# Convolution chunks multiplied raw, with the weights as the stationary operand

**Profiler page.** One profiled execution on the slowest core, in us unless ns is written; L12 is line 12 of the kernel. 1 busy time (PEld: TensorE's weight loads), 2 busy tenths in 40 slices (PEclk: granted clock), 3 DMA queues, 4 the chain that ended last, 5 costly groups with the idle time before them and its releaser, 6 DMA issues.

```text
span 315.3 us, 4824 instructions; the slowest of 8 cores (295.4 to 315.3 us)
## 1 busy us (share of the span) xinstructions
PE 302.4 (96%) x1742; PEld 212.2 (67%) x1742; DVE 232.1 (74%) x436; ACT 191.8 (61%) x310; POOL 67.3 (21%) x65
## 2 busy tenths in 40 slices
PE   7899997899999999999999999999999999989995
PEld 7445644766586877666768686566866769878874
DVE  4687866875989595968697765859968765588761
ACT  6458679759866654878455566757362765744310
POOL 4801102322070202320232230223225110000001
PEclk9999999888888888888888888889999999999999
DMA  5996998983598684633867475296961549440000
GB/s 121 322 347 189 306 324 303 352 341 135 188 323 286 229 310 162 236 137 131 290 245 266 153 249 185 95 323 243 336 211 51 174 182 305 170 166 2 0 2 33
DMA packets 11743, 66.41 MB, mean 211 GB/s; under 512 B 1928, under 2 KB 2824, under 8 KB 4936
## 3 DMA queue, kind: packets, MB, share of 16 engines
q1 hardware_dynamic: 11432, 66.11, 61.0%
q10 hardware_dynamic: 288, 0.00, 0.0%
HBM read 65.58 MB, written 0.52 MB: 210 GB/s over the span
## 4 chain that ended last, share of the span: by engine, by line
PE 85%; DVE 4%; ACT 3%; DMA 3%; issue 3%; SPq 0%; DVEq 0%; ACTq 0%
PE project L943 31%; PE out_sum L943 20%; PE transposed L916 10%; PE project L949 10%; PE mixed L1020 6%; DMA ring<-w_in_dram 3%; PE decay_logs L1008 2%; PE decay_logs L1149 2%; PE project L1176 1%; ACT high L464 1%; DVE conv L762 1%; DVE low L308 1%; PE out_sum L949 1%; ACT decay L533 1%; ACT conv L507 0%
## 5 line engine op out<-in xcount | busy, mean ns | idle before, releaser
L308 DVE TENSOR_TENSOR low<-ring,high 128x2048 fp32r<-128x2048 f32 (+1 forms) x36 | 76.9, 2155 | 7.0 <-ACT high L464 3.7
L943 PE MATMUL out_sum<-ring,gm 128*128 128x512 f32 x128 | 65.5, 660 | 0.0
L464 ACT ACTIVATE high<-ring 128x2048 fp32r<-128x2048 f32 (+1 forms) x31 | 56.5, 1826 | 2.0 <-DMA ring<-wq_dram 1.2
L943 PE MATMUL project<-high,xh 128*128 128x512 f32 (+1 forms) x128 | 55.0, 430 | 0.7 <-ACT xh L464 0.7
L762 DVE SCALAR_TENSOR_TENSOR conv<-transposed,cw,conv 128x127 f32<-128x127 f32 (+2 forms) x192 | 50.5, 339 | 3.2 <-ACT conv L507 3.2
L943 PE MATMUL project<-low,xh 128*128 128x512 f32 (+1 forms) x128 | 52.5, 410 | 0.0
L431 POOL TENSOR_TENSOR xch<-hsT,dtT 128x512 f32<-128x512 f32 x16 | 19.0, 1188 | 153.0 <-ACT hsT L464 153.0
L943 PEld LDWEIGHTS out_sum<-ring,gm 128*128 128x128 f32 x128 | 26.0, 210 | 27.4 <-issue 26.8
L943 PE MATMUL project<-ring,xT 128*128 128x512 f32 x88 | 42.3, 623 | 1.4 <-DMA ring<-w_in_dram 1.4
L784 DVE TENSOR_TENSOR gm<-transposed,nw 128x512 f32<-128x512 f32 x16 | 11.1, 691 | 38.3 <-PE transposed L916 38.3
L949 PE MATMUL project<-high,xl 128*128 128x512 f32 (+1 forms) x128 | 36.3, 410 | 0.0
(11 more groups left out here) (158 smaller groups left out, 407.9 us busy)
## 6 DMA issues: line engine op xcount, KB each, us to landing
ring<-w_in_dram SPq DMA_DIRECT2D x36, 1024.0 KB, 9.3
ring<-w_out_dram SPq DMA_DIRECT2D x16, 1024.0 KB, 7.0
ring<-wq_dram SPq DMA_DIRECT2D x4, 768.0 KB, 5.6
ring<-wo_dram SPq DMA_DIRECT2D x4, 768.0 KB, 9.4
ring<-w_ffn_dram SPq DMA_DIRECT2D x1, 1024.0 KB, 6.1
ring<-wk_dram SPq DMA_DIRECT2D x1, 768.0 KB, 5.7
ring<-wv_dram SPq DMA_DIRECT2D x1, 768.0 KB, 6.0
ring<-lora_dram SPq DMA_DIRECT2D x1, 512.0 KB, 9.3
```

The lines of the kernel that those rows point to most:

```text
L308: subtract(lo, raw, hi.bitcast(F32), ALU.subtract).then_inc(s_low, 1)
L464: nc.scalar.activation(dst, src, ACT.Copy, **kw).then_inc(done, 1)
L943: ins = mm(dst, x, w, start=start and k == 0, stop=stop and not lows and k == len(terms) - 1)
```

**Starting point.**

| what | value |
|---|---|
| time, median of 3 runs | 319.04 us (318.75 to 319.14) |
| the profiled execution's own time | 317.12 us |
| its span on the slowest core (core 0) | 315.3 us |
| spans of the 8 cores | 315.3, 314.9, 295.6, 297.1, 297.0, 299.3, 297.5, 295.4 us |
| mean granted TensorE clock of the 8 cores | 0.905, 0.903, 1.000, 1.000, 0.993, 0.994, 0.998, 1.000 |
| busy on core 0: TensorE, weight loads | 302.4 us (96%), 212.2 us |
| busy on core 0: VectorE, ScalarE, GpSimd | 232.1 (74%), 191.8 (61%), 67.3 us (21%) |
| moved from and to memory | 66.41 MB, mean 211 GB/s |

**Task.**

```python
x = x + mamba(layernorm(x));  x = x + cross_attention(layernorm(x), ctx);  x = x + ffn_and_lora(layernorm(x))

def mamba(x):                                    # x: 128 rows, 512 wide
    proj = x @ in_proj_w.T                       # gate 8192 | hs 8192, B 1024, C 1024 | dt 128
    hBC = silu(depthwise_causal_conv(proj[hs, B, C], 4 taps) + conv_b)   # along the rows
    Y = for each of 128 heads: (C B^T * decay * mask) @ (hs * dt) + hs * D
    g = Y * silu(gate);  group-wise RMS norm;  * norm_w
    return g @ out_proj_w.T
```

**Patch.** All 20 chunks of hs, B and C are multiplied raw, with 128x128 pieces of the weights as the stationary operand and x (transposed, 128 columns) moving: 16 products per chunk. The result has channels on partitions, so the copy to `pre` and the transposes back go, as do the high and low parts of these chunks. An hs product goes to bank PJ[0] (hs 1 to T0 and hs 2 to T1), gate products to PJ[1]. The ring slot of such a chunk is free once its product is done. B 1 and C 1 are projected after the gate of their turn.

```diff
-SPLIT = {"hs": "act", "gate": "act", "B": "act", "C": "act", "wk": "act", ...}
-SPLITS = [c for c in CHUNKS if c[0] in SPLIT and c not in START + [("gate", 0), ("hs", 1), ("hs", 2), ("gate", 1)] + [("hs", 3)] + [("hs", t + 3) for t in range(2, NB - 3, BURST)]]
+SPLIT = {"gate": "act", "wk": "act", "wv": "act", "wq": "act", "wo": "vector", "ffn": "vector"}
+SPLITS = [c for c in CHUNKS if c[0] in SPLIT and c not in [("gate", 0), ("gate", 1)]]
...
         def unit_bank(kind, i):
-            return T0 if kind == "hs" else (Y if kind == "B" else OUT) if i == 0 else T1
+            if kind == "hs":
+                return {1: T0, 2: T1}.get(i, PJ[0])
+            return (Y if kind == "B" else OUT) if i == 0 else T1
...
-            def rows(kind, i):
-                n, u = order(kind, i), unit(kind, i)
-                act.wait_ge(s_used, done(kind, i))
-                if u >= 2:
-                    act.wait_ge(s_preT, u - 1)
-                copy(pre[:, u % 2], PJ[n % 2][:, :], s_pj)
-
             def first_tap(kind, i):
-                act.wait_ge(s_preT, u + 1)
+                act.wait_ge(s_used, done(kind, i))
...
-            def project(kind, i, between=None):
-                n = order(kind, i)
-                if n >= 2:
-                    pe.wait_ge(s_pj, n - 1)
-                product(PJ[n % 2][:, :], xT, xh, xl, (kind, i), CH, s_used, between=between)
-
-            def rows_transposed(kind, i):
...
-                transposes(unit_bank(kind, i), pieces(pre[:, u % 2], CPT, 128), s_preT)
+            def gate_product(t, between=None):
+                if t:
+                    pe.wait_ge(s_pj, t)
+                product(PJ[1][:, :], xT, xh, xl, ("gate", t), CH, s_used, between=between)
+
+            def conv_product(kind, i, between=None):
+                if (kind, i) == ("B", 0):
+                    pe.wait_ge(s_z, 1)
+                elif kind != "hs" and i:
+                    pe.wait_ge(s_hsTe, next(t for t in range(NB) if (kind, i) in extra(t)) + 2)
+                elif (kind, i) == ("hs", 1):
+                    pe.wait_ge(s_xl, 1)
+                elif (kind, i) == ("hs", 2):
+                    pe.wait_ge(s_hsTe, 1)
+                elif kind == "hs" and i:
+                    pe.wait_ge(s_conv, convolved("hs", i - 1 if i > 3 else 0))
+                w, dst = loaded(kind, i), unit_bank(kind, i)
+                for c in range(CPT):
+                    for k in range(KT):
+                        cols = slice(k * CH + c * 128, k * CH + (c + 1) * 128)
+                        ins = mm(dst[:, c * S:(c + 1) * S], w[:, cols], xT[:, k, :], start=k == 0, stop=k == KT - 1)
+                    if between is not None and c == CPT // 2 - 1:
+                        between()
+                ins.then_inc(s_used, 1)
...
             def g_transposed(t):
                 pe.wait_ge(s_g, t + 1)
-                pe.wait_ge(s_conv, 12 * unit("hs", min(t + 2, NB - 1)) + 12)
-                if t == NB - 1:
+                if t:
                     pe.wait_ge(s_gm, t)
+                else:
+                    pe.wait_ge(s_conv, convolved("hs", 1))
                 transposes(T0, pieces(g, CPT, 128), s_gT)
```

More of the change, by code:

```diff
@@ L49, in schedule @@
 def schedule():
-    project, units, chunks, uses = [], [], [], []
+    units, chunks, uses = [], [], []
     def add(kind, i, unit):
-        project.append((kind, i))
         chunks.append((kind, i))
@@ L66, in schedule @@
             add("hs", t + 2, True)
-        for kind, i in extra(t):
-            add(kind, i, True)
         if t >= 1:
@@ L74, in schedule @@
             chunks.append(("out", t - 1))
+        for kind, i in extra(t):
+            add(kind, i, True)
     wq, wo = [("wq", kv) for kv in range(XKV)], [("wo", kv) for kv in range(XKV)]
@@ L77, in schedule @@
     uses += [("out", NB - 1), ("wk", 0)] + wq[:3] + [("wv", 0), wq[3]] + wo + [("lora", 0), ("ffn", 0)]
-    return project, units, chunks, uses
+    return units, chunks, uses
 def extra(t):
@@ L87 @@
 START = [("hs", 0), ("B", 0), ("C", 0)]
-PROJECT, UNITS, CHUNKS, USES = schedule()
-SPLIT = {"hs": "act", "gate": "act", "B": "act", "C": "act", "wk": "act", "wv": "act", "wq": "act", "wo": "vector", "ffn": "vector"}
-SPLITS = [c for c in CHUNKS if c[0] in SPLIT and c not in START + [("gate", 0), ("hs", 1), ("hs", 2), ("gate", 1)] + [("hs", 3)] + [("hs", t + 3) for t in range(2, NB - 3, BURST)]]
+UNITS, CHUNKS, USES = schedule()
+SPLIT = {"gate": "act", "wk": "act", "wv": "act", "wq": "act", "wo": "vector", "ffn": "vector"}
+SPLITS = [c for c in CHUNKS if c[0] in SPLIT and c not in [("gate", 0), ("gate", 1)]]
 def high_done(kind, i):
@@ L185, in decoder_layer @@
             decay = sb1("decay", [128, DECAYS, HB, S])
-            pre = sb1("pre", [128, 2, CH])
             conv = sb1("conv", [128, 2, CPT, S])
@@ L245, in decoder_layer @@
         s_cum, s_seg = sem("cum_stored"), sem("seg_loaded")
-        s_pj = sem("projection_read")
-        s_preT, s_tap, s_conv, s_silu = sem("rows_transposed"), sem("first_tap"), sem("tap_added"), sem("conv_silu")
+        s_pj = sem("gate_read")
+        s_tap, s_conv, s_silu = sem("first_tap"), sem("tap_added"), sem("conv_silu")
         s_cb, s_cbm = sem("cb_product"), sem("cb_masked")
@@ L264, in unit @@
             return UNITS.index((kind, i))
-        def order(kind, i):
-            return PROJECT.index((kind, i))
         def done(kind, i):
@@ L320, in unit_bank, with convolved @@
         def unit_bank(kind, i):
-            return T0 if kind == "hs" else (Y if kind == "B" else OUT) if i == 0 else T1
+            if kind == "hs":
+                return {1: T0, 2: T1}.get(i, PJ[0])
+            return (Y if kind == "B" else OUT) if i == 0 else T1
         def q_bank(kv):
             return PJ[0 if kv == 1 else 1]
+        def convolved(kind, i):
+            return 12 * unit(kind, i) + 12
         def cb_bank(n):
@@ L516, in gate @@
             def gate(t):
-                n = order("gate", t)
                 act.wait_ge(s_used, done("gate", t))
@@ L520, in gate @@
                     act.wait_ge(s_g, t)
-                nc.scalar.activation(sg[:, :], PJ[n % 2][:, :], ACT.Silu).then_inc(s_pj, 1)
+                nc.scalar.activation(sg[:, :], PJ[1][:, :], ACT.Silu).then_inc(s_pj, 1)
             def hs_rows(t):
@@ L544, in kq_ready @@
                 copy(dst, src[0:XD, :].rearrange("p (h s) -> p h s", s=S), s_kqTe)
-            rows("hs", 0)
             act.wait_ge(s_par, 32)
             first_tap("hs", 0)
-            rows("B", 0)
             first_tap("B", 0)
@@ L552, in _ @@
             copy(dtT[:, :].rearrange("p (u k j) -> p k u j", k=4, j=4), T1[:, 0:NH].rearrange("p (k u j) -> p k u j", k=4, j=4), s_dtT)
-            rows("C", 0)
+            first_tap("C", 0)
             silu("hs", 0)
-            first_tap("C", 0)
-            rows("hs", 1)
+            first_tap("hs", 1)
             silu("B", 0)
             hs_rows(0)
-            first_tap("hs", 1)
             silu("C", 0)
@@ L562, in _ @@
             decays(0)
-            rows("hs", 2)
             decays(1)
@@ L576, in _ @@
                         first_tap(kind, i)
[L577 to L582, removed]
                 for b in late[1:2]:
                     decays(b)
-                for kind, i in extra(t + 1):
-                    take(kind, i)
-                if late and ahead:
+                if ahead:
                     first_tap("hs", t + 2)
@@ L590, in _ @@
                     decays(b)
-                if t < NB - 1:
-                    take("out", t)
                 if t == NB - 2:
@@ L595, in _ @@
                     copy(ch[:, :, :], tiles(T1[:, :]), s_ch2)
-                    take("out", NB - 1)
                 if t == NB - 1:
                     take("wk", 0)
[L599 to L602, removed]
                 for b in late[3:]:
@@ L818, in _ @@
                     taps(kind, i)
-                if t:
-                    take_l("hs", t + 3)
                 dve.wait_ge(s_y, t + 1)
@@ L826, in _ @@
                 dve.wait_ge(s_y1, t + 1)
-                dve.wait_ge(s_pj, order("gate", t) + 1)
+                dve.wait_ge(s_pj, t + 1)
                 if t:
@@ L835, in _ @@
                     taps("hs", t + 2)
[L836 to L841, removed]
                 if t == NB - 1:
@@ L955, in normed @@
                 transposes(T0, pieces(xn, KT, 128), s_xnT)
-            def project(kind, i, between=None):
-                n = order(kind, i)
-                if n >= 2:
-                    pe.wait_ge(s_pj, n - 1)
-                product(PJ[n % 2][:, :], xT, xh, xl, (kind, i), CH, s_used, between=between)
-            def rows_transposed(kind, i):
[L964 to L973, removed]
+            def gate_product(t, between=None):
[4 more added lines that the diff above has]
+                if (kind, i) == ("B", 0):
                     pe.wait_ge(s_z, 1)
-                if kind != "hs" and i:
+                elif kind != "hs" and i:
```

(32 more changed lines are left out.)

**After the run.** Run time went down by 7.2%.

The changed kernel took 297.07 us (median; 295.35, 295.35, 298.79 and one of 317.03) against 319.09 us for the kernel before (318.75 to 321.61, 4 runs). The ratio is 0.928, with an interval of 0.918 to 0.937; it leaves out the 317.03 us run, in which two cores stood at a mean granted clock of 0.905, while in the other three every core's was 0.992 or more. The four of the kernel before are all over 318 us. So most of the difference can only be understood through the granted clock.

A forecast was written before the change was run, and what follows sets the result against it. TensorE was taken to bound the kernel, so its time per hs, B or C chunk counts. Its own work gave -0.9 us and fewer waits -2.6 us, in sum -3.5 us: 315.5 us, range 309 to 321 us.

The forecast's parts named there:

- The step that failed: Core 0 at 0.81 clock: nine split chunks lose 0.41 us each, three raw gain 0.65 us each; +1.7 us.
- TensorE's price of the new form: hs, B, C products: 32 passes take about 4.24 us, from B-by-C's 8 passes in 1.06 us.
- The balance of split and raw chunks: At 0.81 clock, a split chunk (3.83 us before) loses 0.41 us, a raw one (4.89 us) gains 0.65 us.
- the six chunks of the start: Before the 0.81 stretch, six raw chunks lose four transposes each, 8 taking 0.87 us: -2.6 us.
- The two split chunks after the stretch at 0.81: After the low-clock stretch, two formerly split chunks come out about even.
- The sum at full clock: Whole kernel: -0.9 - 2.6 = -3.5 us, giving 315.5 us; TensorE's terms were mostly priced at 0.81 clock.
- -0.9 for TensorE's own work: Whole kernel, TensorE alone: +1.7 us in the 0.81 stretch, -2.6 us before it, about even after.
- about 2 us between 40 and 60 us: At 40 to 60 us TensorE, busy 17.02 of 20 us behind ScalarE and VectorE, gets about 2 us back.
- about half a microsecond for transposes that wait for a copy: Transposes no longer wait for a copy: half a microsecond or so gained.
- the relief of ScalarE and VectorE: ScalarE loses 20 copies and 11 roundings, VectorE 11 subtractions; most of it is off the path.
- The way to a slower end: Nothing back at 40-60 us, and low-clock price for all 20 chunks or 5% dearer loads (+4 us): about 322 us; slower 0.24.
- The ring left room: Chunks hold ring slots until their product is done; the transfer engines' 0.55 share at 120 to 140 us leaves room.

**Why the prediction was wrong.**

**The step that failed** is the one that priced TensorE's work "in the stretch where core 0 is granted 0.81 of the clock" as if the changed kernel would have the same stretch: a change of the granted clock was put at nothing, and no reason was given. The forecast was 315.5 us, 309 to 321; measured were 297.07 us. The main cause of the measured outcome is the granted clock: of the 22 us it made some 17, the change's own gain at full clock 4.6. The kernel before had cores at 0.81 in 36 of 37 runs (317 to 332 us, as far as their core clocks are known), the changed kernel in 6 of 18, and its other twelve took 295.4 to 299.1 us. The profile before showed the size of what was at stake: six cores at full clock took 295 to 299 us, two at low clock 315 us. No case was made for the clock to stay away, so no part of the range reached that low.

**What in the change keeps the clock** is mainly the form of the six chunks multiplied in the first 45 us (hs 0 to 3, B 0 and C 0), as far as counts can show it. With these six alone put back to x stationary, copied and transposed, one of 10 runs was at full clock, against 12 of 18 of the whole change. With only these six and two chunks of later turns changed it was 3 of 7; with nine split chunks of later turns put back, 4 of 6. Over all, kernels with the old start were at full clock in 4 of 63 runs, kernels with the new one in 21 of 39. Whether it is the products' shape or the copies and transposes between them isn't settled (with wide products and no transposes 3 of 8 runs were at full clock). Nor is why the changed kernel with the rounding and subtracting of eleven chunks left in was at full clock in only 2 of 8: it has the new start, and in its profile the clock fell near 16 us, before that work begins. So the start is not the whole of it, and by which mechanism it acts stays open.

The Trainium skill, in "TensorE: Matmul & The Clock Gate", section "Seeing it yourself", has a limiter of the peak current that takes a die to 13/16 of the clock, 81.2%, once three of its cores run dense matmuls. The level agrees with the measured 0.81. That it takes the whole die doesn't: before the change cores 0 and 1 fell and cores 2 and 3 of the same die kept 1.000. And in the changed kernel all eight cores, with TensorE busy for 95 to 97% of the span, had a mean clock of 0.993 or more. The measurement decides. That the fall is due to current isn't shown by any run here.

**TensorE's price of the new form was right.** The forecast was 4.24 us a chunk at the low clock, from the product of B by C, which had the same shape before. A changed chunk in a low-clock stretch took 4.27 us; at full clock 3.57.

```profile
61.72 4.27 PE project L945 x32
```

This is a row of the chain of waits on core 5 of the kernel with its six first chunks multiplied wide and not transposed: an hs product of the new form at 0.81.

**The balance of split and raw chunks was right in sign, and short of two terms.** It said that a formerly split chunk loses and a formerly raw one gains. At full clock a steady turn with a split chunk went from 11.72 to 11.96 us. With nine split ones put back the cores took 291.2 to 293.5 us, no more than the changed kernel's 290.7 to 293.8; with the nine raw ones back, those at 1.000 took 295.1 and 296.7 us. But the six chunks of the start were credited with their transposes alone, while the new product costs 0.13 us more than the raw one (3.57 for 3.44). The two split chunks after the stretch at 0.81 were called about even, while at full clock the new product costs 3.57 us against 2.80 + 0.44 = 3.24 us.

**The sum at full clock came near for another reason than the one given.** The forecast was -3.5 us: -0.9 for TensorE's own work, and -2.6 for waits, where its text gave about 2 us between 40 and 60 us and about half a microsecond for transposes that wait for a copy. On core 3, at full clock in both, the kernel went from 297.1 to 292.5 us, -4.6. TensorE's work made 0.5 us of that (281.3 to 280.8), the waits 4.1. The start gave what was expected of it, nearly: up to the mixing product of turn 2 TensorE's work fell by 1.65 us (2.6 were forecast, without the 0.13 us a chunk) and its idle time by 1.7 us (about 2 were forecast). What was undersized is the relief of ScalarE and VectorE after that, of which most was held to be off the path: between the mixing products of turns 2 and 8 TensorE's idle time fell from 2.06 to 0.06 us, and the waits for copies, put at half a microsecond, were 3.1 us over the whole kernel on this core. The changed kernel with the rounding and subtracting left in agrees with it: a core at clock 1.000 took 299.0 us, and the gain was gone.

**At low clock the same sum was too large.** Where two cores did fall in the changed kernel they took 315.3 and 315.0 us, against 315.3 and 314.9 us before: no gain per core. One reason may be that on core 0 of the kernel before, at 0.81, the waits for copies were 1.1 us only, so that there was less to win; no profile of such a changed core was taken. Of the six such runs of the changed kernel four took 317.0 to 317.4 us, the other two 337.8 and 339.6. The one run of the kernel before at full clock took 301.7 us, against 295.4 to 299.1 us of the changed kernel's twelve.

**The way to a slower end didn't come.** It needed loads of the stationary weights that take 5% more a chunk, or nothing back between 40 and 60 us. Neither was so: the new product took 4.27 us at 0.81 for a forecast of 4.24, and TensorE was busy for 19.35 of the 20 us on core 0, against 17.02 before.

**The ring left room, as was said.** A chunk now holds its ring slot until its product is done, and the transfers kept up: their engines' share from 120 to 140 us rose from 0.55 to 0.72, and TensorE was busy for all of it.

**What to carry to other kernels.**

Before costing a change by rows, compare the granted clock of all cores: if a few are at 0.81 and the rest at full clock, the largest term is whether that stretch occurs, and it belongs in the range in either direction. The times of such a kernel can fall in two clusters. So count the runs in each cluster over many executions, compare parts of a change by those counts, and cost the change itself on cores that kept their clock, with TensorE's work and its idle time apart. For a product whose result is wanted with channels on partitions, making the weights the stationary operand cost what the wide product does within 0.13 us here (3.57 for 3.44 us) and spared the copy and four transposes. Against a split fp32r product with transposes it cost TensorE 0.33 us more a chunk (3.57 for 3.24), which the waits that went with the copies, roundings and subtractions made up for in this kernel: a core took the same time with nine such chunks put back.

**What the runs showed of the hardware.**

- The low clock, 0.81, held for about 160 us in each of the five profiles that have it: from 55 to 215 us in the kernel before, from 55 to 216 us with the six chunks put back, from 16 to 175 us with the six wide and untransposed, and likewise from 16 us with every chunk raw and with the rounding left in. TensorE was as busy when it ended as in it. Other runs had it for longer: cores with a mean clock of 0.84 took 329 us (10 of 33 runs of the kernel before), for which it must have held some 275 us, an estimate from these two numbers and the 0.81.
- It took cores by pairs (0 and 1, 2 and 3, 4 and 5, 6 and 7) in all 106 runs whose core clocks are known, and left the other pair of the die at full clock in many of them, as in the kernel before's profile (0.905, 0.903, 1.000, 1.000).
- In the profiles it came at one of two places, near 16 us in the first projections, or near 55 us, where the first fp32r product with 512 columns begins. Yet leaving out the fp32r products of hs, B and C (1 of 8 runs at full clock) or keeping those of hs (4 of 6) didn't decide how often it came, while the form of what ran in the first 45 us went with it (4 of 63 runs at full clock against 21 of 39).
- 32 passes of 128x128 by 128 columns with a fresh stationary operand each took 3.57 us at full clock and 4.27 us at 0.81, 0.112 and 0.133 us a pass. Raw products with as many columns in all and a quarter of the stationary operands took 3.44 and 4.21 us, so that the additional loads cost 0.13 us at most.
